# The edge layer of a graph network without its products with zeros

**Profiler page.** One profiled execution on the slowest core, in us unless ns is written; L12 is line 12 of the kernel. 1 busy time (PEld: TensorE's weight loads), 2 busy tenths in 40 slices (PEclk: granted clock), 3 DMA queues, 4 the chain that ended last, 5 costly groups with the idle time before them and its releaser, 6 DMA issues. The chain is left out here.

```text
span 3335.3 us, 51363 instructions
## 1 busy us (share of the span) xinstructions
PE 2601.0 (78%) x17964; PEld 1322.3 (40%) x17965; DVE 2427.5 (73%) x5269; ACT 1199.7 (36%) x2348; POOL 1346.8 (40%) x1592
## 2 busy tenths in 40 slices
PE   5888879999969999964996666666666666675489
PEld 3555534333443433452664312232223222332365
DVE  7899879999959999983336767666666666666367
ACT  5888820000010000021221145555555555555311
POOL 2666610000000000004705777777776667661045
PEclk8999989999979999966998877888788878877689
DMA  5000000000040000022423588888887777773333
GB/s 165 9 10 10 9 31 14 14 14 17 2 74 14 14 14 14 4 72 79 121 87 104 187 250 243 243 250 253 245 243 226 235 221 229 229 216 118 101 119 114
DMA packets 239537, 384.85 MB, mean 115 GB/s; under 512 B 83880, under 2 KB 166762, under 8 KB 237465
## 3 DMA queue, kind: packets, MB, share of 16 engines
q0 software_dynamic: 78928, 248.68, 25.2%
q1 hardware_dynamic: 157129, 129.41, 13.0%
q10 hardware_dynamic: 3200, 3.21, 0.3%
HBM read 330.98 MB, written 54.26 MB: 116 GB/s over the span
## 5 line engine op out<-in xcount | busy, mean ns | idle before, releaser
L1150 PE MATMUL dense_p_o<-dense_W,feat 128*32 128x512 f32 (+1 forms) x8400 | 881.3, 544 | 22.8 <-DVE dense_W L1092 22.6
L1092 DVE SCALAR_TENSOR_TENSOR dense_W<-layer_B,steep,cnt 128x512 f32<-128x512 f32 (+1 forms) x1400 | 848.9, 679 | 52.6 <-PE dense_p_o L1150 49.1
L2324 POOL DMA_INDIRECT Wd<-tab_d,ixq x544 | 525.1, 965 | 216.0 <-issue 155.6
L1150 PEld LDWEIGHTS dense_p_o<-dense_W,feat 128*32 128x32 f32 x8400 | 363.5, 110 | 511.5 <-DVE dense_W L1092 225.4
L2499 PE MATMUL strips_p_sg<-strips_sv,strips_oh 128*32 128x512 f32 x2000 | 343.4, 766 | 263.6 <-DVE strips_sv L2364 156.9
L1549 POOL MEMSET edst<- 128x782 int32 x1 | 0.8, 750 | 1005.2 <-POOLq L1193 1005.2
L2364 DVE TENSOR_TENSOR strips_sv<-Wd,strips_p_s 128x1024 f32<-128x1024 f32 (+1 forms) x164 | 179.7, 1095 | 193.5 <-ACT strips_p_s L2428 193.4
L2487 PE MATMUL strips_p_b<-strips_wrs,strips_ohT 96*128 96x256 bf16 x1000 | 181.1, 313 | 165.8 <-DVE strips_ohT L2335 144.3
L729 POOL TENSOR_SCALAR mix_L<-mix_back,encode_lowT 128x128 bf16<-128x128 f32 x392 | 242.4, 635 | 140.7 <-PE mix_p_c L890 140.6
L1107 ACT COPY dense_part<-dense_p_o 128x512 f32<-128x512 f32 (+1 forms) x42 | 19.6, 540 | 720.7 <-PE dense_p_o L1150 720.7
L2428 ACT ACTIVATE strips_p_s<-strips_tv 128x1024 f32<-128x1024 f32 (+1 forms) x250 | 225.5, 902 | 142.3 <-DVE strips_sv L2364 129.6
(11 more groups left out here) (447 smaller groups left out, 3943.8 us busy)
## 6 DMA issues: line engine op xcount, KB each, us to landing
strips_row<-dlr_d SPq DMA_DIRECT2D x250, 96.0 KB
ew<-in_ew SPq DMA_DIRECT2D x16, 1024.0 KB, 5.0
hx_d<-strips_hrow SPq DMA_DIRECT2D x25, 512.0 KB
layer_B<-rise_d SPq DMA_DIRECT2D x12, 1024.0 KB, 4.6
Wd<-tab_d,ixq POOLq DMA_INDIRECT x544
Wd<-in_fWd SPq DMA_DIRECT2D x8, 1024.0 KB, 10.0
tab_d<-feat SPq DMA_DIRECT2D x50, 128.0 KB, 2.7
tab_d<-gated_in_rowg SPq DMA_DIRECT2D x25, 256.0 KB, 2.0
```

The source lines that it names most:

```text
L1092: o = nc.vector.scalar_tensor_tensor(out=out, in0=rise, scalar=C.steep[:, q * H + h:q * H + h + 1], in1=count, op0=ALU.max, op1=ALU.mult)
L1150: m = nc.tensor.matmul(p_o[c % 2][h * MT:(h + 1) * MT, a, 0:n], feat[:, q, h, lo:lo + MT], W[t % 2][:, h, 0:n], start=(q == 0), stop=(q == ...
L2324: gp.indirect_dma_start(out=G[n % RING][:, part(g) + j, :], out_offset=None, in_=C.tab3[:, :], in_offset=bass.IndirectOffsetOnAxis(ap=inde ...
```

**Starting point.**

- time, median of 3 runs: 3336.3 us (3334.41 to 3338.79)
- the profiled execution, its own time: 3336.96 us
- its span: 3335.3 us, 51363 instructions
- TensorE (PE) busy: 2601.0 us, 78%
- VectorE (DVE) busy: 2427.5 us, 73%
- ScalarE (ACT) busy: 1199.7 us, 36%
- GpSimd (POOL) busy: 1346.8 us, 40%
- `sums`, L2499, 2000 matmuls: 343.4 us busy, 766 ns each
- `nil`, L2510, 450 matmuls in the page's count: 155.6 us busy, 431 ns each
- `expand`, L2487, 1000 matmuls: 181.1 us busy, 313 ns each

**Computes.**

```python
def _L1_gnn_ref(x, src, dst, W_w, W_b, U_w, U_b, V_w, V_b, attn_l, attn_r, gamma, beta):
    Wh = x @ W_w + W_b
    Uh = x @ U_w + U_b
    Vh = x @ V_w + V_b
    out_src = Wh * attn_l
    out_dst = Wh * attn_r
    sigma = jax.nn.sigmoid(out_src[src] + out_dst[dst])
    sum_sigma_h = jax.ops.segment_sum(Vh[src] * sigma, dst, num_segments=N)
    sum_sigma = jax.ops.segment_sum(sigma, dst, num_segments=N)
    h = Uh + sum_sigma_h / (sum_sigma + 1e-06)
    ...
```

**Change tried.** The two products with the zero tile in each step but a block's first are taken out, with the tile, its memset and its semaphore.

```diff
-        oh = [sb(f"oh{k}", [P, H, QP]) for k in range(4)]; nil = sb("nil", [P, 2 * D], BF16)
+        oh = [sb(f"oh{k}", [P, H, QP]) for k in range(4)]
...
-                    nc.vector.memset(nil[:, :], 0.0).then_inc(s_nil, 1)
                     masks(0)
                     masks(1)
...
                     def group(g):
                         if g + 2 < NG4:
                             expand(g + 2)
-                        if g == 1:
-                            pe.wait_ge(s_nil, 1)
-                        if g % QC:
-                            for n in range(2):
-                                nc.tensor.matmul(p_sg[:, :], nil[:, 0:P], nil[:, :], start=False, stop=False)
                         sums(g)
```

More of the change, by code:

```diff
@@ L2205, in stage_strips @@
         s_gm = [sem(f"s_gm{k}") for k in range(RING)]
-        s_row = [sem(f"s_row{k}") for k in range(RR)]; s_ip = sem("s_ip"); s_wr = [sem(f"s_wr{k}") for k in range(3)]; s_oT = sem("s_oT"); s_nil = sem("s_nil"); s_oh = sem("s_oh"); s_b = sem("s_b"); s_t = sem("s_t")
+        s_row = [sem(f"s_row{k}") for k in range(RR)]; s_ip = sem("s_ip"); s_wr = [sem(f"s_wr{k}") for k in range(3)]; s_oT = sem("s_oT"); s_oh = sem("s_oh"); s_b = sem("s_b"); s_t = sem("s_t")
         s_s = sem("s_s"); s_s2 = sem("s_s2"); s_use = sem("s_use"); s_sg = sem("s_sg"); s_tot = sem("s_tot")
```

**Effect.** The edit cost 0.77% of the run time.

The changed kernel takes 3363.31 us (median of 8 runs, 3359.97 to 3367.29); the kernel before took 3337.54 us beside it (8 runs, 3334.41 to 3342.64). The ratio is 1.0077, 95% interval 1.0066 to 1.0087: 26 us slower, with 450 matmuls and their weight loads fewer. The profiled execution after took 3366.75 us.

The account below looks back on a forecast made before the run. The loop of TensorE, VectorE and ScalarE was taken to set the pace, above GpSimd's floor. Saving 32 us less 15 us for the clock gave 17 us saved: 3319 us predicted, range 3270 to 3375.

Parts of the forecast that it names:

- the price of the lower clock: In thin stretches without zero products the clock is low more often, mostly where TensorE waits anyway; 0.6 us a block, 15 us.
- a later rise in the dense stretch: Inside the dense stretch the clock rises later, costing 0.6 us a block, 15 us in all.
- Five steps of 0.52 us, halved for VectorE: In the gapless stretch, 2.6 us a block removed, 65 us; VectorE leaves about half, 1.3 us a block, 32 us.
- the zero products outside the dense stretch save nothing: Elsewhere in a block they fill time in which TensorE waits for VectorE, so removing them gives nothing.
- VectorE as the next limit: VectorE, at over 3 us of work in a wide step, takes over as limit, leaving about half the 2.6 us.
- The loop of TensorE, VectorE and ScalarE: Sets the stage's pace of 46.8 us a block, TensorE alone limiting it in one stretch of each block.
- GpSimd's 42.5 us a block: A block's 34 gathers, at 40 in 50 us, set a floor 4.3 us below the present pace.
- The way to the slower side: Clock stays low into the dense stretch: 2 to 3 us a block beyond what is saved, ending at 3375 us.

**Why the prediction was wrong.**

It was forecast that leaving out the zero products would save 17 us; it cost 26.

The terms used here: a block is 128 destination nodes, worked through in ten steps, 0 to 9. The dense stretch begins with the sums of step 5; from the sums of step 6 on TensorE goes without a gap to the last products with `W1`, in step 8. Its entry is step 5 and the start of step 6. Parts of a block are means of 21 blocks of one profile of each kernel.

**Main cause.** Without the zero products TensorE's granted clock in the stage fell from 0.80 to 0.70, and part of that fell where TensorE's work is awaited. One such place is step 2 of each block, in which ScalarE stands idle until the sums, a small product and four transposes are done. These took 3.38 us in place of 2.11 on average, and the parts of a block around steps 1 and 2 grew by 1.19 us, net of the products that they no longer run. The other place is the entry into the dense stretch, where the clock rose later: the part from the sums of step 5 to the last products with `W1` took 10.62 us, against 9.00 in a kernel that leaves the products out of steps 6 to 9 alone, 1.62 us more. Against these 2.81 us stand 1.32 us saved in the dense stretch and 0.31 in steps 3 and 4. The difference is 1.18 us, the measured growth of a block (1.17 us, in 24 blocks).

With the products put back in steps 1 and 2 alone the kernel took 3321.95 us, against 3363.31 with none and 3337.28 with all of them: the parts around steps 1 and 2 were 1.35 us shorter than with none, and the part into the dense stretch 0.59. With all of them moved ahead of the expansions it took 3336.72, so their place between expansions and sums is not what helped.

**The step that failed** was the price of the lower clock: "Most of that falls where TensorE waits anyway", with 0.6 us a block for a later rise in the dense stretch. Steps 1 and 2 were put at nothing and cost 1.19 us; the later rise cost 1.62. The first error took an engine's waits as slack for all of its instructions. TensorE does wait for VectorE before the sums of step 2, but by 0.28 us in the block shown, and behind those sums stand the transposes for which ScalarE had been idle 5.55 us already before the change. A wait ahead of an instruction says that it is not limited by its own engine's backlog; whether its duration is on the path is seen from who waits for its result. From ScalarE's copy of the transposes to the sums of step 3 it is 5.84 us in every one of the 21 blocks, before and after.

**The saving came out by luck.** Five steps of 0.52 us, halved for VectorE, were to give 1.3 us a block. Three such steps stand ahead of the last products with `W1`, not five, and a step of the dense stretch went from 2.96 to 2.52 us, 0.44 less: again 1.3 us. The zero products behind the last products with `W1` gave nothing, since from there to the next block it is 8.73 or 8.74 us in every kernel measured. With the products left out of steps 6 to 9 alone, the part of the block up to those products was 1.32 us shorter, and the kernel took 3328.78 us. That the zero products outside the dense stretch save nothing was not right either: from the sums of step 3 to those of step 5 it is 0.31 us less without them. In the changed kernel the gain was eaten at the entry:

```profile
2672.96 1.89 PE L2498 MATMUL strips_p_sg<-strips_sv,strips_oh 128*32 128x512 f32 x8 [2.48 <-DVE strips_sv L2364]
2674.78 1.95 PE L2522 MATMUL strips_p_h<-strips_xT,strips_w 128*128 128x128 f32 x8
...
2679.62 1.07 PE L2498 MATMUL strips_p_sg<-strips_sv,strips_oh 128*32 128x512 f32 x8
...
2682.15 1.07 PE L2498 MATMUL strips_p_sg<-strips_sv,strips_oh 128*32 128x512 f32 x8
```

These rows of TensorE's timeline after are the stretch's first step, at the lower level, and the sums of two later ones, 2.53 us apart (2679.62 to 2682.15). The products with `W1` of step 5 took 2.04 us on average after and 1.37 before, where 1.16 is their time at the higher level. On average this part of the block is 0.30 us longer than before, not 1.3 shorter. With the products kept in steps 6 to 9 alone, nearly every block paid both the late rise of the clock and the products, and the kernel took 3408.95 us.

**VectorE as the next limit** was also wrong: TensorE still goes without a gap through the dense stretch at 2.52 us a step. Two of a block's steps there are narrow ones, with a quarter of the edges; that this is what spares VectorE was not tested.

**What held.** The loop of TensorE, VectorE and ScalarE sets the pace, with GpSimd's 42.5 us a block, for 34 gathers at 40 in 50 us, as a floor that no kernel's mean block reached: the shortest was 46.87 us. The dense stretch lies on the path, and zero products in it cost time. The way to the slower side was named, the clock staying low into the dense stretch, and it is the larger of the two losses, 1.62 us a block. Its price did not fit its own terms: 2 to 3 us a block beyond what is saved would be 50 to 75 us in 25 blocks, so 3386 to 3411 us and not 3375.

The lower clock in steps 1 and 2 as a cause is shown by the run that restores it there. The split of the loss among the parts of a block comes from single profiles. Of the 1.62 us at the entry, the products in steps 1 and 2 alone gave back 0.59, and those in steps 3 to 5 the other 1.03. Yet the kernel that keeps the products in all of steps 1 to 5 took 6.8 us more than the one that keeps them in steps 1 and 2, and its mean block in the profile is shorter (46.87 us against 47.14): that difference is not explained by these parts.

**What to carry to other kernels.**

Useless products on TensorE can be worth keeping where they hold its clock up for an instruction that another engine stands idle for. Here two steps of ten were enough (3321.95 us), three more steps with them cost 6.8 us, and in the stretch where TensorE has no gap leaving them out gained 8.5 us. Before taking such work out, list the waits of the other engines on TensorE, and price each awaited instruction at both levels of the clock from rows of the same trace. Compare the stretches of a period one by one: the mean clock was lower in the fastest kernel here than in the kernel before.

**What was not expected of the hardware.**

The clock fell to 0.50 behind an idle time of 2.87 us in the kernel after, while it was still 1.00 behind 2.16 us in the kernel before. It also fell without a long wait. In the next block after, TensorE's timeline reads:

```profile
2650.89 0.61 PE L2486 MATMUL strips_p_b<-strips_wrs,strips_ohT 96*128 96x256 bf16 x4 [1.70 <-DVE strips_ohT L2335]
2652.22 1.64 PE L2498 MATMUL strips_p_sg<-strips_sv,strips_oh 128*32 128x512 f32 x8 [0.72 <-DVE strips_sv L2364]
2653.79 0.60 PE L2536 MATMUL strips_p_h<-strips_sel,strips_LT 128*128 128x8 f32 x2
```

The expansions run at the higher level, the sums change in their midst (1.64 us, between 1.07 and 1.94), and the product behind them is at the lower one, with no idle time over 1.70 us in these rows. So in these rows the length of the last wait alone does not tell which level the next instruction meets.

A second surprise is how regular it is. With the products kept in steps 6 to 9 alone, 12 of the 21 blocks took 51.20 us to within 0.01, each with the same pattern of levels; in the kernel before, blocks went between 46.6 and 48.8 us, with one of 51.2.
